# A dual-attention kernel: the channel-attention matrix turned by a transposing DMA instead of by TensorE

**Profile.** One profiled execution on the slowest core, in us unless ns is written; L12 is line 12 of the kernel. 1 busy time (PEld: TensorE's weight loads), 2 busy tenths in 40 slices (PEclk: granted clock), 3 DMA queues, 4 the chain that ended last, 5 costly groups with the idle time before them and its releaser, 6 DMA issues.

```text
span 399.2 us, 5736 instructions
## 1 busy us (share of the span) xinstructions
PE 387.6 (97%) x2062; PEld 201.6 (51%) x2062; DVE 296.1 (74%) x507; ACT 263.4 (66%) x397; POOL 47.4 (12%) x45
## 2 busy tenths in 40 slices
PE   7799999999999999999999999999999999999995
PEld 3545644446554544455466444454454554555444
DVE  4999997765797978568898858365779786979511
ACT  3526876786698765588696668538667689766600
POOL 1400122102000800010000210402000300000013
PEclk9999999999999999999999999999999999999999
DMA  7800447269026375651575426488344397365735
GB/s 244 314 4 0 107 106 158 54 141 177 0 54 158 72 160 109 136 106 38 123 159 115 97 53 151 106 166 137 77 103 112 99 213 158 81 132 129 158 108 186
DMA packets 154979, 47.89 MB, mean 120 GB/s; under 512 B 151716, under 2 KB 152680, under 8 KB 154952
## 3 DMA queue, kind: packets, MB, share of 16 engines
q1 hardware_dynamic: 153552, 43.47, 49.5%
q0 software_dynamic: 1248, 4.06, 2.9%
q10 hardware_dynamic: 152, 0.00, 0.0%
HBM read 5.58 MB, written 4.19 MB: 24 GB/s over the span
## 4 chain that ended last, share of the span: by engine, by line
PE 88%; DVE 6%; ACT 2%; issue 1%; POOL 1%; POOLq 0%; DVEq 0%; ACTq 0%
PE sum_ps L1032 14%; PE sum_ps L1033 14%; PE sum_ps L1034 14%; PE score_ps L1032 12%; PE score_ps L1034 12%; PE score_ps L1033 12%; PE score_ps L1164 3%; PE score_ps L1192 3%; PE score_ps L1278 2%; PE score_ps L1178 1%; DVE pieces L626 1%; DVE bn_raw L861 1%; POOL xn_l L404 1%; ACT exps L464 1%; DVE negmax L830 1%
## 5 line engine op out<-in xcount | busy, mean ns | idle before, releaser
L626 DVE SCALAR_TENSOR_TENSOR pieces<-exps,recip,pieces 128x1024 f16<-128x1024 f32 x64 | 89.3, 1405 | 6.2 <-ACT pieces L476 5.9
L830 DVE TENSOR_REDUCE negmax<-score_ps 128x1 f32<-128x1024 f32 x64 | 77.8, 1215 | 15.2 <-PE score_ps L1164 8.2
L476 ACT ACTIVATE pieces<-exps,recip 128x1024 f16<-128x1024 f32 x64 | 72.1, 1138 | 18.1 <-DVE recip L838 15.3
L464 ACT ACTIVATE exps<-score_ps,negmax_s,block 128x1024 f32<-128x1024 f32 x32 | 38.4, 1199 | 22.6 <-DVE negmax_s L831 21.2
L464 ACT ACTIVATE exps<-score_ps,negmax_s,scales 128x1024 f32<-128x1024 f32 x32 | 38.4, 1200 | 18.7 <-DVE negmax_s L831 12.5
L1032 PE MATMUL score_ps<-xn_h,g_h 128*128 128x512 f16 x128 | 48.5, 379 | 0.3 <-DVE g_l L623 0.3
L1032 PE MATMUL sum_ps<-land,v_h 128*128 128x512 f16 x128 | 48.5, 379 | 0.0
L1034 PE MATMUL score_ps<-xn_h,g_l 128*128 128x512 f16 x128 | 48.5, 379 | 0.0
L1033 PE MATMUL score_ps<-xn_l,g_h 128*128 128x512 f16 x128 | 48.5, 379 | 0.0
L1034 PE MATMUL sum_ps<-land,v_l 128*128 128x512 f16 x128 | 48.5, 379 | 0.0
L1033 PE MATMUL sum_ps<-land,v_h 128*128 128x512 f16 x128 | 48.5, 379 | 0.0
(11 more groups left out here) (242 smaller groups left out, 688.3 us busy)
## 6 DMA issues: line engine op xcount, KB each, us to landing
x<-in_x_dram SPq DMA_DIRECT2D x8, 512.0 KB, 4.4
out_dram<-x POOLq DMA_DIRECT2D x15, 256.0 KB, 3.2
land<-pieces SPq DMA_TRANSPOSE x64, 3.8
x<-in_L_conv_wk_dram SPq DMA_DIRECT2D x1, 256.0 KB, 5.6
x<-in_L_conv_wq_dram SPq DMA_DIRECT2D x1, 256.0 KB, 5.9
x<-in_L_conv_wo_dram SPq DMA_DIRECT2D x1, 256.0 KB, 6.1
x<-in_L_conv_wv_dram SPq DMA_DIRECT2D x1, 256.0 KB, 6.4
land<-in_L_conv_wd_dram SPq DMA_DIRECT2D x1, 256.0 KB, 6.0
```

The costliest lines, as they stand in the source:

```text
L464: act.activation(exps[:, n % DEPTH, :], score_ps[s][:, :], ACT.Exp, bias=negmax_s[:, at], scale=unit_of(use), accum_out=rowsum[:, at]).the ...
L476: act.activation(pieces[:, n % DEPTH, 0, :], exps[:, n % DEPTH, :], ACT.Copy, scale=recip[:, n % RING:n % RING + 1]).then_inc(high_piece, 1)
L626: return dve.scalar_tensor_tensor(dst, src, scale, high_part, ALU.mult, ALU.subtract)
L830: link(dve.tensor_reduce(negmax[:, at], ps[:, :], AX.X, ALU.max, negate=True))
```

**Timings so far.**

| what | value |
|---|---|
| time, median of 3 runs (lowest to highest) | 400.05 us (399.82 to 401.85) |
| profiled execution | 400.98 us, span of the core 399.2 us |
| TensorE matmul busy | 387.6 us, 97% |
| VectorE, ScalarE, GpSimd busy | 296.1, 263.4, 47.4 us |
| transposing DMAs on the SyncE queue | 64 of tiles, 8 of x1 |
| chain that ended last | TensorE 88%, VectorE 6%, ScalarE 2% |

**Task.**

```python
# block 0
h = group_norm(x); q, k, v = conv1x1(h, wq, bq), conv1x1(h, wk, bk), conv1x1(h, wv, bv)
w = softmax(einsum('bcq,bck->bqk', q, k) * scale)
x = x + conv1x1(einsum('bqk,bck->bcq', w, v), wo, bo)
# block 1
att = einsum('bcn,bdn->bcd', fa, fa)
att_c = softmax(max(att, axis=-1) - att)             # 256 x 256, "E" in the kernel
out_ch = beta * einsum('bcd,bdn->bcn', att_c, fa) + x
att_s = softmax(einsum('bkn,bkm->bnm', fb, fc))
out_pos = alpha * einsum('bcm,bnm->bcn', fd, att_s) + x
return out_ch + out_pos
```

**Patch.** E stays unscaled in fp32. VectorE multiplies the reciprocal by beta (the second scalar of `gains`), ScalarE writes the scaled high fp16 piece (hE) and VectorE the low one (lE) into one tile `e_parts`, 128 x 1024 fp16 in all. One transposing DMA per image (XE) on the SyncE queue turns both pieces into `et`, and the sums wait for it. TensorE has no step ET, and the step takes no PSUM slot, so later uses of the three slots fall one on. There is one `et`, so XE of image b waits until the sums of image b-1 have read it.

```diff
 PE_ORDER
-    O0.1.0x1 S0.1.5 O0.1.0x1 ET.0 S0.1.6 O2.0.0x1 S0.1.7 FD.0.1 ...
+    O0.1.0x1 S0.1.5 O0.1.0x1 S0.1.6 O2.0.0x1 S0.1.7 FD.0.1 ...
     (ET.1, ET.2 and ET.3 are taken out in the same way)
 ACT_ORDER
-    expE.0 a2.0.1 exp2.0.3 hFD.0.0 a2.0.2 exp0.1.4 a2.0.3 hET.0 exp0.1.5 ...
+    expE.0 a2.0.1 exp2.0.3 hFD.0.0 a2.0.2 hE.0 exp0.1.4 a2.0.3  exp0.1.5 ...
-    ... hFD.2.1 exp2.2.5 a2.2.4 hET.2 ...
+    ... hFD.2.1 exp2.2.5 hE.2 a2.2.4  ...
     (hE.1 and hE.3 stand where hET.1 and hET.3 stood)
 DVE_ORDER
-    max0.1.4 nE.0 b2.0.1 lFD.0.0 r2.0.3 b2.0.2 max0.1.5 fx.1.0.0 lET.0 r0.1.4 b2.0.3 ...
+    max0.1.4 nE.0 b2.0.1 lFD.0.0 r2.0.3 b2.0.2 lE.0 max0.1.5 fx.1.0.0  r0.1.4 b2.0.3 ...
-    ... r2.2.4 max2.2.6 r2.2.5 fx.3.1.1 fx.3.1.0 lET.2 ...
+    ... r2.2.4 max2.2.6 lE.2 r2.2.5 fx.3.1.1 fx.3.1.0  ...
     (lE.1 and lE.3 stand where lET.1 and lET.3 stood)
 SP_ORDER
-    Tx11 XD.0.0 Tx1 XD.0.1 Tx8 XD.1.0 Tx5 XD.1.1 Tx14 XD.2.0 Tx2 XD.2.1 Tx9 XD.3.0 Tx2 XD.3.1 Tx12
+    Tx11 XD.0.0 Tx1 XD.0.1 Tx3 XE.0 Tx5 XD.1.0 Tx5 XD.1.1 Tx8 XE.1 Tx6 XD.2.0 Tx2 XD.2.1 Tx9 XD.3.0 Tx1 XE.2 Tx1 XD.3.1 Tx7 XE.3 Tx5
-        et_h, et_l = sb("et_h", [P, CH, C], f16), sb("et_l", [P, CH, C], f16)
+        e_parts = sb("e_parts", [P, CH, 2, C], f16)
+        et = sb("et", [P, CH, 2, CH, P], f16)
 SyncE
+                elif step[0:2] == "XE":
+                    _, (b,) = numbers(step)
+                    sp.wait_ge(e_split, b + 1)
+                    if b:
+                        sp.wait_ge(x1_read, b * CHUNKS)
+                    sp.dma_start_transpose(et[:, :, :, :, :].rearrange("p m a i q -> p (m a i) q"),
+                                           e_parts[:, :, :, :].rearrange("p m a c -> p (m a c)")).then_inc(e_turned, 16)
 ScalarE
-                elif name == "hET":
-                    s, ps = full(step[1:])
-                    high(et_h[:, :, :], rows_of(ps[:, 0:QC])).then_inc(score_staged[s], 1)
+                elif name == "hE":
+                    b = n[0]
+                    if b:
+                        act.wait_ge(e_turned, 16 * b)
+                    act.wait_ge(e_scale_made, b + 1)
+                    for m in range(CH):
+                        last = act.activation(e_parts[:, m, 0, :], e_sb[:, m, :], ACT.Copy, scale=recip_e[:, m:m + 1])
+                    last.then_inc(e_high, 1)
 VectorE
                     dve.wait_ge(recip_e_made, n[0] + 1)
+                    dve.tensor_scalar(recip_e[:, :], recip_e[:, :], gains[:, 1:2], None, ALU.mult)\
+                        .then_inc(e_scale_made, 1)
+                elif name == "lE":
+                    dve.wait_ge(e_scale_made, n[0] + 1)
+                    dve.wait_ge(e_high, n[0] + 1)
                     for m in range(CH):
-                        last = dve.tensor_scalar(e_sb[:, m, :], e_sb[:, m, :], recip_e[:, m:m + 1], gains[:, 1:2],
-                                                 ALU.mult, ALU.mult)
-                    last.then_inc(e_made, 1)
-                elif name == "lET":
-                    s, ps = staged(step[1:])
-                    low(et_l[:, :, :], rows_of(ps[:, 0:QC]), et_h[:, :, :]).then_inc(score_done[s], 1)
+                        last = scaled_low(e_parts[:, m, 1, :], e_sb[:, m, :], recip_e[:, m:m + 1], e_parts[:, m, 0, :])
+                    last.then_inc(e_split, 1)
 TensorE
+            def e_of(m, i):
+                return [et[:, m, piece, i, :] for piece in range(2)]
-            def square_turn(use, src):
-                s, ps = enter(use)
-                for dh in range(CH):
-                    for m in range(CH):
-                        last = pe.transpose(ps[:, dh * C + m * P:dh * C + (m + 1) * P], src[:, m, cols(dh)], ident[:, :])
-                last.then_inc(score_full[s], 1)
 in sum_steps (the same in tail)
-                        done(f"ET.{b}")
+                        pe.wait_ge(e_turned, 16 * (b + 1))
...
-                        last = product(sum_ps[m][:, 0:size], both(et_p, every, i, cols(m)), x1_of(b, c, i, slice(0, size)),
+                        last = product(sum_ps[m][:, 0:size], e_of(m, i), x1_of(b, c, i, slice(0, size)),
```

More of the change, by code:

```diff
@@ L34 @@
     FBC.0 V.1.1 O0.1.0x2 ATT.0 S2.0.0 O0.1.0x1 S2.0.1 O0.1.0x1 AT.0 O0.1.0x1 S2.0.2 O0.1.0x1 S2.0.3 S0.1.4 FD.0.0
-    O0.1.0x1 S0.1.5 O0.1.0x1 ET.0 S0.1.6 O2.0.0x1 S0.1.7 FD.0.1 S2.0.4 O2.0.0x5 S2.0.5 S2.0.6 O2.0.0x1 G.2.0
+    O0.1.0x1 S0.1.5 O0.1.0x1 S0.1.6 O2.0.0x1 S0.1.7 FD.0.1 S2.0.4 O2.0.0x5 S2.0.5 S2.0.6 O2.0.0x1 G.2.0
     O2.0.0x3 S0.2.0 S2.0.7 S0.2.1 O0.1.1x8 S0.2.2 O2.0.1x1 S0.2.3 O2.0.1x1 FBC.1 G.2.1 O2.0.1x1 V.2.0 O2.0.1x2 ATT.1
     S2.1.0 S2.1.1 O2.0.1x3 AT.1 O2.0.1x1 S0.2.4 S0.2.5 S2.1.2 O2.0.1x1 V.2.1 O0.2.0x3 S2.1.3 O0.2.0x1 S2.1.4 FD.1.1
-    O0.2.0x2 FD.1.0 ET.1 S0.2.6 O0.2.0x2 S0.2.7 S2.1.5 O2.1.0x1 S2.1.6 O2.1.0x5 G.3.0 S2.1.7 O2.1.0x4 S0.3.0 S0.3.1
+    O0.2.0x2 FD.1.0 S0.2.6 O0.2.0x2 S0.2.7 S2.1.5 O2.1.0x1 S2.1.6 O2.1.0x5 G.3.0 S2.1.7 O2.1.0x4 S0.3.0 S0.3.1
     S0.3.2 S0.3.3 O0.2.1x1 G.3.1 O0.2.1x7 V.3.0 S0.3.4 S0.3.5 O2.1.1x1 FBC.2 O2.1.1x2 S0.3.6 S0.3.7 O2.1.1x3 ATT.2
     S2.2.0 O2.1.1x4 S2.2.1 V.3.1 O0.3.0x1 AT.2 O0.3.0x2 S2.2.2 S2.2.3 O0.3.0x1 S2.2.4 O0.3.0x4 FD.2.1 S2.2.5
-    O0.3.1x5 S2.2.6 O0.3.1x2 ET.2 O0.3.1x1 FD.2.0 S2.2.7 O2.2.0x2 FBC.3 O2.2.0x3 ATT.3 O2.2.0x1 S2.3.0 O2.2.0x1 AT.3
-    O2.2.0x1 S2.3.1 O2.2.0x1 S2.3.2 O2.2.0x1 FD.3.0 O2.2.1x1 S2.3.3 O2.2.1x2 S2.3.4 O2.2.1x3 ET.3 S2.3.5 O2.2.1x2
+    O0.3.1x5 S2.2.6 O0.3.1x2 O0.3.1x1 FD.2.0 S2.2.7 O2.2.0x2 FBC.3 O2.2.0x3 ATT.3 O2.2.0x1 S2.3.0 O2.2.0x1 AT.3
+    O2.2.0x1 S2.3.1 O2.2.0x1 S2.3.2 O2.2.0x1 FD.3.0 O2.2.1x1 S2.3.3 O2.2.1x2 S2.3.4 O2.2.1x3 S2.3.5 O2.2.1x2
     S2.3.6 O2.2.1x2 FD.3.1 S2.3.7 O2.3.0x10 O2.3.1x1 TL O2.3.1x9
@@ L49 @@
     exp0.1.3 a0.1.3 x1h.0.1 hG.1.1 hV.1.0 base.0.0 hFBC.0.0 hFBC.0.1 hV.1.1 cA.0 exp2.0.0 exp2.0.1 a2.0.0 exp2.0.2
-    expE.0 a2.0.1 exp2.0.3 hFD.0.0 a2.0.2 exp0.1.4 a2.0.3 hET.0 exp0.1.5 base.0.1 a0.1.4 a0.1.5 exp0.1.6 xnh.2.0
+    expE.0 a2.0.1 exp2.0.3 hFD.0.0 a2.0.2 hE.0 exp0.1.4 a2.0.3  exp0.1.5 base.0.1 a0.1.4 a0.1.5 exp0.1.6 xnh.2.0
     xnh.2.1 a0.1.6 x1h.1.0 exp0.1.7 hFD.0.1 exp2.0.4 a0.1.7 hG.2.0 exp2.0.5 a2.0.4 exp2.0.6 exp0.2.0 a2.0.5 a2.0.6
@@ L53 @@
     base.1.0 a0.2.3 cA.1 exp2.1.0 xb.2.1 exp2.1.1 a2.1.0 a2.1.1 exp0.2.4 exp0.2.5 a0.2.4 hV.2.1 exp2.1.2 a0.2.5
-    expE.1 a2.1.2 exp2.1.3 hFD.1.1 a2.1.3 exp2.1.4 a2.1.4 hFD.1.0 hET.1 exp0.2.6 xnh.3.0 xb.3.0 a0.2.6 xnh.3.1
+    expE.1 a2.1.2 exp2.1.3 hFD.1.1 a2.1.3 exp2.1.4 a2.1.4 hFD.1.0 hE.1 exp0.2.6 xnh.3.0 xb.3.0 a0.2.6 xnh.3.1
     exp0.2.7 exp2.1.5 hG.3.0 exp2.1.6 a0.2.7 a2.1.5 a2.1.6 base.1.1 exp2.1.7 exp0.3.0 a2.1.7 exp0.3.1 a0.3.0 a0.3.1
@@ L57 @@
     a0.3.4 exp0.3.6 a0.3.5 exp0.3.7 cA.2 exp2.2.0 a0.3.6 a0.3.7 hV.3.1 a2.2.0 exp2.2.1 expE.2 xb.3.1 exp2.2.2 a2.2.1
-    exp2.2.3 a2.2.2 a2.2.3 x1h.3.0 exp2.2.4 hFD.2.1 exp2.2.5 a2.2.4 hET.2 exp2.2.6 x1h.3.1 hFD.2.0 a2.2.5 base.2.1
+    exp2.2.3 a2.2.2 a2.2.3 x1h.3.0 exp2.2.4 hFD.2.1 exp2.2.5 hE.2 a2.2.4  exp2.2.6 x1h.3.1 hFD.2.0 a2.2.5 base.2.1
     a2.2.6 hFBC.3.0 hFBC.3.1 exp2.2.7 cA.3 base.3.0 exp2.3.0 a2.2.7 a2.3.0 expE.3 exp2.3.1 hFD.3.0 exp2.3.2 a2.3.1
-    exp2.3.3 exp2.3.4 hET.3 a2.3.2 a2.3.3 exp2.3.5 a2.3.4 a2.3.5 exp2.3.6 hFD.3.1 a2.3.6 exp2.3.7 a2.3.7 base.3.1
+    exp2.3.3 exp2.3.4 hE.3 a2.3.2 a2.3.3 exp2.3.5 a2.3.4 a2.3.5 exp2.3.6 hFD.3.1 a2.3.6 exp2.3.7 a2.3.7 base.3.1
 """.split()
@@ L68 @@
     lFBC.0.0 lFBC.0.1 lV.1.1 max2.0.0 sA.0 max2.0.1 aA.0 minE.0 r2.0.0 r2.0.1 max2.0.2 max2.0.3 b2.0.0 r2.0.2
-    max0.1.4 nE.0 b2.0.1 lFD.0.0 r2.0.3 b2.0.2 max0.1.5 fx.1.0.0 lET.0 r0.1.4 b2.0.3 r0.1.5 max0.1.6 r0.1.6 fx.1.0.1
+    max0.1.4 nE.0 b2.0.1 lFD.0.0 r2.0.3 b2.0.2 lE.0 max0.1.5 fx.1.0.0  r0.1.4 b2.0.3 r0.1.5 max0.1.6 r0.1.6 fx.1.0.1
     max0.1.7 b0.1.4 b0.1.5 max2.0.4 r0.1.7 lFD.0.1 b0.1.6 r2.0.4 max2.0.6 max2.0.5 b0.1.7 lG.2.0 fo.0.0.1 r2.0.5
@@ L73 @@
     b0.2.2 b0.2.3 r2.1.0 r2.1.1 aA.1 max0.2.4 b2.1.0 max0.2.5 fo.0.1.0 r0.2.4 fo.0.1.1 b2.1.1 r0.2.5 max2.1.2 minE.1
-    b0.2.4 lV.2.1 r2.1.2 max2.1.3 b0.2.5 r2.1.3 nE.1 max2.1.4 lFD.1.1 r2.1.4 b2.1.2 b2.1.3 lFD.1.0 lET.1 max0.2.6
+    b0.2.4 lV.2.1 r2.1.2 max2.1.3 b0.2.5 r2.1.3 nE.1 max2.1.4 lFD.1.1 r2.1.4 b2.1.2 b2.1.3 lFD.1.0 lE.1 max0.2.6
     fx.2.0.1 fx.2.0.0 b2.1.4 r0.2.6 max2.1.5 max2.1.6 max0.2.7 b0.2.6 r0.2.7 r2.1.5 max2.1.7 lG.3.0 b0.2.7 r2.1.6
@@ L79 @@
     minE.2 max2.2.2 b0.3.7 b2.2.0 max2.2.3 r2.2.1 max2.2.4 fx.3.0.0 r2.2.2 r2.2.3 fx.3.0.1 max2.2.5 b2.2.1 b2.2.2
-    b2.2.3 nE.2 lFD.2.1 r2.2.4 max2.2.6 r2.2.5 fx.3.1.1 fx.3.1.0 lET.2 r2.2.6 b2.2.4 x1l.3.1 lFD.2.0 b2.2.5 max2.2.7
+    b2.2.3 nE.2 lFD.2.1 r2.2.4 max2.2.6 lE.2 r2.2.5 fx.3.1.1 fx.3.1.0  r2.2.6 b2.2.4 x1l.3.1 lFD.2.0 b2.2.5 max2.2.7
     lFBC.3.0 lFBC.3.1 b2.2.6 sA.3 r2.2.7 max2.3.0 aA.3 minE.3 r2.3.0 max2.3.1 b2.2.7 fo.2.0.0 fo.2.0.1 max2.3.2
-    r2.3.1 b2.3.0 nE.3 max2.3.3 lFD.3.0 b2.3.1 r2.3.2 max2.3.4 max2.3.5 r2.3.3 lET.3 r2.3.4 b2.3.2 b2.3.3 r2.3.5
+    r2.3.1 b2.3.0 nE.3 max2.3.3 lFD.3.0 b2.3.1 r2.3.2 max2.3.4 max2.3.5 r2.3.3 lE.3 r2.3.4 b2.3.2 b2.3.3 r2.3.5
```

(16 more changed lines are left out.)

**After the run.** The edit hardly moved the run time (-0.32%).

The changed kernel takes 399.23 us (median of 22 runs, 398.38 to 401.12) beside 400.61 us for the kernel before (22 runs, 399.82 to 402.77). The ratio is 0.9968 with a 95% interval of 0.9955 to 0.9981, which is 1.3 us less (0.8 to 1.8).

The account below looks back on a forecast made before the run. The prediction took TensorE to bound the kernel, busy 387.6 us of the 399.2 us span. Its terms were 400.05 - 1.7 (turns) + 1.2 (wait in image 0) = 399.5 us, with a range of 398.0 to 401.7 us.

Parts of the forecast that it names:

- The turns: TensorE's queue: removing four turns of E, each four fp32 transposes taking 0.43 us, saves 1.7 us, or 0.4%.
- The wait in image 0: Second sum of image 0: TensorE stalls 1.2 us for the turned E, whose transposing DMA takes 3.8 to 4.4 us.
- No wait in images 1 to 3: Four to nine microseconds of other matmuls between the turn and its first reader cover the transfer; no stall counted.
- The slower side, all images waiting: Extra transposes queue with the tiles': each image stalls TensorE 1.2 us, late tiles add 0.5 us; 405.2 us; slower: chance 0.17.

**Why the prediction was right.**

The prediction was 399.5 us, no measurable change by half a per cent; measured were 399.23 us, 0.32% less. The main cause: TensorE bounds the kernel, four turns of four fp32 transposes left its queue at 0.44 us each (1.75 us), and the DMA that took their place makes TensorE wait for E again, 0.85 us in image 0 and 0.2 to 2.0 us in image 2. With the turns left out and E used unturned the kernel took 397.8 us beside 400.7, of which the starts of the same matmuls in two profiles show 1.75 us for the turns; with four transposes per image put back into the changed kernel it took 400.4 beside 398.8.

The mechanism was right, and so was the view that the change is small. The size was not: 0.5 us less was forecast, and 1.3 us less (0.8 to 1.8) was measured. That 399.5 us lies so near 399.23 us is partly luck, since the sum started from 400.05 us, the median of three runs of the kernel before, and 22 runs of it gave 400.61 us.

- **The turns, 1.7 us.** Right. Each of the four is a step of 0.44 us in the starts of matched matmuls, 1.75 us in all.
- **The wait in image 0, estimated at 1.2 us.** Right in kind, and 0.35 us too large. The sum began 0.81 to 0.85 us late. Two errors went against each other. The DMA of E landed 2.9 us after its issue, where the estimate took 3.8 to 4.4 us from transposes of tiles and of x1 as if they were of equal size; they are twice as big. And the SyncE queue, held by the tile's transpose ahead, issued E 0.93 us after its low piece was done, which the prediction named without a price of its own. With the split of E and its DMA one step earlier in image 0 the wait is gone; the kernel then took 398.5 us.
- **No wait in images 1 to 3.** Right for 1 and 3, where no step over 0.08 us appears, and wrong for image 2. There some four microseconds of other matmuls lie between the place of the turn and the reader, but E was split only at the end of the first of them, and its DMA then stood behind two others on the SyncE queue. The wait was 0.2 and 0.4 us in two profiles and 2.0 us in a third, where one of the sixteen parts of the transfer landed 1.6 us late beside an instruction fetch.
- **Not in the sum: a shorter slot wait.** A score tile some 15 us behind the first use of E waited 0.8 us for its PSUM slot before; without the turns' slots it waits 0.5 us, a gain of 0.3 us.
- **Not in the sum: the end.** From the last matmul to the end the kernel before took 4.6 and 4.9 us in two profiles, the changed one 4.3, 3.8 and 4.1 us: 0.7 us less on average. TensorE's shorter program needs 16 fetches of instructions where it had 17, and the seventeenth fell among the last stores. With 18 small matmuls added at the start, for the same columns, the fetch was back and the end took 5.1 us.
- **The slower side, all images waiting.** It did not come: images 1 and 3 did not wait. Nor did the tiles behind land late enough to count: four idle transposes added to the kernel before, which TensorE did not read, brought one wait of 0.5 us for a tile and a ratio of 1.0008 (0.9998 to 1.0018).

The terms together, 1.75 - 0.85 + 0.3 - 0.2 + 0.7 = 1.7 us, stand beside 1.3, 1.8 and 1.8 us measured on three occasions (1.3 us with an interval of 0.8 to 1.8). The forecast gain of 0.5 us fell short by two gains that it did not have, 1.0 us together, and by a wait in image 0 that it made too long; the wait that it missed in image 2 took a little of this back. A late part met the DMA of E in one of three profiles of the changed kernel, and how often it does in other executions is not known; runs of one kernel lie 2 to 3 us apart, and the start alone moved a matmul at 8 us by 0.9 us between two profiles of the changed kernel.

**What to carry to other kernels.**

A transpose moved from a busy TensorE to a DMA gains its matmuls at once, and loses the wait of its first reader. Before pricing the DMA from another one in the trace, compare the sizes of the two. Then look at what stands ahead of it in the issuing queue, and split and issue it earlier, which here gave 0.5 us more by the matched matmuls, too little to tell in the times. Before a fraction of a per cent is put down to an edit, match the matmuls of two profiles step by step, take a second profile of each, and look at the stretch after the last matmul: the length of a program can move its fetches and with them the time.

**What the runs showed of the hardware.**

- **DMA transfers land late beside instruction fetches.** A packet of 16384 bytes on queue q8 came with one of the sixteen parts of a transpose 1.6 us late, and in another run with a transpose of x1 that ended 1.8 us later. In thirteen profiles 19 of the 224 transposes that met a packet on q8 have a gap of over 1.1 us in their landing, and none of the 752 others. Longer by 18 matmuls and as many weight loads, TensorE's program cost 2.3 us, none of it on TensorE's own columns: the profile shows 1.0 us more after the last matmul and 1.5 us in the longer wait for E. The Trainium skill, Runtime: NRT & Kernel Launch, section Instruction fetch mechanics, says that an engine's instructions are refilled in blocks of 16 KiB through a DMA queue of its own, and that the cost of crossing a block is mostly hidden. The size agrees with the 16384 bytes of the trace, and "mostly" with the 205 transposes that met a packet and landed without such a gap; the 2.3 us of the longer program are not hidden. The Trainium skill, Trainium Kernel Development and Optimization, section Key Constraints, says that DMAs issued from the SyncE, ScalarE and GpSimd queues run on the same 16 DMA engines and interleave. Whether a fetch shares an engine with the late part no run here shows, since the trace does not tell the engine of a packet.
- **Issuing a transposing DMA takes time on SyncE,** 1.2 to 1.4 us for E and 1.3 to 4.6 us for a tile in the first profile of the changed kernel, and the next waits behind it: in image 2 E was split by 322.6 us and issued at 323.57.
- **The smaller transpose landed sooner:** the 128 x 1024 fp16 of E took 2.7 to 3.1 us in all profiles but for the one late part (4.3 us), the 128 x 2048 fp16 of a tile 3.6 us at least and 3.8 us at the median. How much of the difference is the size's was not tested by itself.
- **The clock rose at another moment in each run.** Granted at full speed (2.4 GHz) from 8.8 us on in one profile of the kernel before and from 6.4 us in one of the changed kernel; until then warming matmuls start every 0.43 us, from then on every 0.21 us.
